# A decoder block on one core: the edge between self-attention and cross-attention is taken out

**Profile.** The page is one execution under the profiler, slowest core; times in us unless marked ns, Lnnn a source line. Parts: engine busy times, 40 slices in busy tenths (PEclk is TensorE's granted clock), DMA queues, the critical chain, the costliest instruction groups (busy, mean ns, idle before and its releaser), DMA issues.

```text
span 670.9 us, 11711 instructions
## 1 busy us (share of the span) xinstructions
PE 607.0 (90%) x4571; PEld 445.2 (66%) x4571; DVE 499.6 (74%) x806; ACT 323.3 (48%) x766; POOL 212.4 (32%) x191
## 2 busy tenths in 40 slices
PE   5999999999999996769997999999999999979753
PEld 5699967876778663349897596784876858635321
DVE  0897899899989886652663847969869699676574
ACT  1677665576566666512513053352731636434333
POOL 3133442442053013036072514445136342020110
PEclk9999999999999998879998999999999999998986
DMA  8978491362245724035010101010010100000000
GB/s 293 420 186 209 110 212 48 101 151 59 93 87 117 221 86 117 10 119 92 1 49 19 30 14 36 1 48 1 23 43 0 47 18 3 17 0 17 0 16 31
DMA packets 40271, 52.74 MB, mean 79 GB/s; under 512 B 25994, under 2 KB 30737, under 8 KB 38681
## 3 DMA queue, kind: packets, MB, share of 16 engines
q1 hardware_dynamic: 32729, 34.71, 17.5%
q0 software_dynamic: 7488, 17.29, 10.5%
HBM read 43.46 MB, written 4.16 MB: 71 GB/s over the span
## 4 chain that ended last, share of the span: by engine, by line
PE 45%; DVE 8%; ACT 2%; issue 1%; POOL 0%; DVEq 0%
PE ring L1249 12%; PE ring L1178 6%; PE ring L1266 4%; PE s_ps L1217 4%; PE ring L1184 3%; PE ring L1165 3%; PE ring L1240 3%; PE ring L1286 3%; PE s_ps L1212 2%; PE ring L1200 1%; PE ring L1195 1%; PE ring L1229 1%; DVE w_in L85 1%; DVE hq L90 1%; PE ring L1274 1%
## 5 line engine op out<-in xcount | busy, mean ns | idle before, releaser
L645 PE MATMUL proj_ps<-x_t,w_in 128*128 128x224 f32 x512 | 107.9, 365 | 7.3 <-DMA w_in<-in_w_qk 7.2
L257 POOL DMA_INDIRECT rows_kv<-key_table,row_idx x64 | 63.0, 984 | 146.1 <-PE ring L1240 92.3
L645 PEld LDWEIGHTS proj_ps<-x_t,w_in 128*128 128x128 f32 x512 | 96.3, 194 | 11.2 <-issue 7.2
L1249 PE MATMUL ring<-w_in,oc_t 128*128 128x512 f32 x224 | 97.3, 592 | 0.0
L842 ACT ACTIVATE prob<-score_ps,smax 112x112 f32<-112x112 f32 x256 | 65.9, 367 | 53.0 <-DVE smax L921 53.0
L1249 PEld LDWEIGHTS ring<-w_in,oc_t 128*128 128x128 f32 x224 | 42.3, 190 | 50.6 <-issue 50.2
L1120 POOL TENSOR_TENSOR w_in<-w_in,up 128x1024 f32<-128x1024 f32 (+1 forms) x12 | 24.7, 2080 | 93.5 <-ACT w_in L1413 93.5
L921 DVE TENSOR_REDUCE smax<-score_ps 112x8 f32<-112x896 f32 x32 | 34.8, 1088 | 17.6 <-PE score_ps L666 17.3
L1519 DVE SCALAR_TENSOR_TENSOR xprob<-outside,s_ps 112x512 f32<-112x512 bf16 x16 | 10.3, 683 | 48.3 <-PE s_ps L1217 48.3
L1347 ACT ACTIVATE q_n<-ring 128x448 f32<-128x448 f32 x32 | 17.0, 573 | 46.2 <-PE ring L1184 46.2
L928 DVE TENSOR_REDUCE ssum<-prob 112x8 f32<-112x896 f32 x32 | 34.3, 1071 | 4.1 <-ACT prob L842 4.1
(11 more groups left out here) (174 smaller groups left out, 1284.7 us busy)
## 6 DMA issues: line engine op xcount, KB each, us to landing
rows_kv<-in_ctx_t SPq DMA_DIRECT2D x8, 750.0 KB, 5.5
w_in<-in_w_o SPq DMA_DIRECT2D x4, 1024.0 KB, 5.2
w_in<-in_w_qk SPq DMA_DIRECT2D x3, 1024.0 KB, 13.4
raw<-in_w_down POOLq DMA_DIRECT2D x4, 704.0 KB, 7.4
key_table<-key_rows POOLq DMA_DIRECT2D x8, 281.2 KB, 7.0
x_t<-in_x_t SPq DMA_DIRECT2D x4, 448.0 KB, 5.1
x_all<-in_x SPq DMA_DIRECT2D x1, 1792.0 KB, 10.0
out<-x_all SPq DMA_DIRECT2D x7, 256.0 KB, 2.0
```

The lines of the kernel that those rows point to most:

```text
L257: pool.indirect_dma_start(rows_kv[half][:, t, :], None, table[:], bass.IndirectOffsetOnAxis(row_idx[:, b * NT + t:b * NT + t + 1], 0))\
L645: mm = pe.matmul(r[:, i * 2 * T:(i + 1) * 2 * T], wqk[:, j, 2 * e + i, c, :], x_t[pair % 2][:, c, :], start=(c == 0), stop=(c == DC - 1))
L1249: mm = pe.matmul(r[:, :], oc_t[:, h, at:at + P], wvo[:, h, :], start=(h == 0), stop=(h == NH - 1))
```

**Starting point.**

| | before |
|---|---|
| median time of three runs | 672.11 us |
| the profiled execution's own time | 672.7 us |
| its span | 670.9 us |
| TensorE (PE) busy | 607.0 us, 90% |
| VectorE (DVE) busy | 499.6 us, 74% |
| ScalarE (ACT) busy | 323.3 us, 48% |
| PE busy and granted clock, 260 to 270 us | 7.26 us, 0.66 |
| 270 to 280 us | 6.43 us, 0.83 |
| 280 to 290 us | 8.18 us, 1.00 |
| 290 to 300 us | 4.92 us, 0.66 |
| 300 to 310 us | 10.00 us, 1.00 |

**Task.**

```python
x = _layernorm(x + attn(x))        # 16 heads: (softmax(q1 k1) - lam * softmax(q2 k2)) v, then o_w
x = _layernorm(x + xattn(x, ctx))  # compressed keys kv_c = ctx W_kvc, queries through W_dq, W_uq, W_qr (rotary);
                                   # a query sees only the 9 keys that end at its seg_id; then W_uv, W_o
x = _layernorm(x + ffn(x))         # gate, up and down with fp8 rounding of weights and of activations
```

**Modification.** There is one block now, so that the engines don't meet between the parts. The first five tiles of x are normalised in the steps 28 and 29. The first queries of the cross-attention are computed between the pieces of work on the last heads. The last three pieces of w_down, with their scaling, rounding and turning, and the products O13, O14 and O15 move behind the edge, the transpose of the weights' scales into the first batch; the first two rotations of gathered keys and the load of W_qr move ahead of it. PSUM and SBUF buffers are placed in another order, so that the early work finds its place, and the names of the first part's ring get a prefix. Those placements, the renaming and the helpers that only moved are left out here.

```diff
         wuv_t = early.rearrange("p (h n) -> p h n", h=NH)
+        block = top.enter_context(nc.Block())
         with ExitStack() as st:
...
                 return ("M", ()) if i == 4 else None
+            NORM_AT = STEPS - 4
             BEHIND = {1: 6, 2: 5}
...
                     put("J", (NF - 2,), "D")
-            put("S", (), "A")
-            put("O", (13,), "A")
-            put("O", (14,), "A")
-            put("J", (NF - 1,), "D")
-            put("O", (15,), "A")
+            LATE_PIECES, LATE_O = range(STEPS - 1, STEPS + 2), range(13, NH)
             assert STEPS + 2 == len(pieces.pieces)
...
                         sp.dma_start(wuv_t, a["w_uv_t"]).then_inc(wuv_in, 16)
-                    turn_piece(s)
-                sp.wait_ge(drain_act, drains_until(place["S", ()])[1])
-                sp.dma_start(scales[:], scale_rows[:]).then_inc(scales_out, 16)
+                    if s not in LATE_PIECES:
+                        turn_piece(s)
             @block.gpsimd
...
                         join_heads(NF - 2)
-                pieces.scales(pe, bank("S")).then_inc(fill, 1)
-                turn(STEPS - 1)
-                join_values(13)
-                join_values(14)
-                heads_out(STEPS - 1)
-                join_heads(NF - 1)
-                join_values(15)
             @block.scalar
...
-                    pieces.scale(act, s + 1)
...
+                    if s + 1 not in LATE_PIECES:
+                        pieces.scale(act, s + 1)
                     front = in_front(s)
...
                             store_product(h)
-                act.activation(scale_rows[:], drain("S")[0:2 * FC + DC, 0:P], ACT.Copy).then_inc(drain_act, 1)
-                store_att(STEPS - 1)
-                norm_deviation(act, 0, 0)
-                store_product(13)
-                store_product(14)
-                store_heads(STEPS - 1)
-                pieces.scale(act, STEPS + 1)
-                norm_deviation(act, 0, 1)
-                store_product(15)
+                    if s == NORM_AT:
+                        norm_deviation(act, 0, 0)
             @block.vector
...
                     top(s)
-                    round_piece(s)
-                    pieces.inverse(dve, s + 1)
+                    if s not in LATE_PIECES:
+                        round_piece(dve, s)
+                    if s + 1 not in LATE_PIECES:
+                        pieces.inverse(dve, s + 1)
                     combine(s)
...
                         add_y(*front[1])
-                round_piece(STEPS)
-                norm_variance(dve, 0)
-                pieces.inverse(dve, STEPS + 1)
+                    if s == NORM_AT:
+                        norm_variance(dve, 0)
+                    if s == NORM_AT + 1:
+                        normalise_tiles(dve, 0, 0, x_ready)
                 add_y(NF - 2)
-                normalise_x(dve, 0, 0)
-                add_y(NF - 1)
-                norm_variance(dve, 1)
-                normalise_x(dve, 0, 1)
-                round_piece(STEPS + 1)
         xq_s = keep("xq_s", [P, NF])
...
                 if b < 0:
-                    return (("XT", "A"), ("QC", "A"), ("QR", "DD"), ("QN", "AAAA"), ("KT", "AAA"),
-                            ("XT1", "A"), ("QC1", "A"), ("QR1", "DD"), ("QN1", "AAAA"))
+                    return (("XT", "A"), ("O13", "A"), ("QC", "A"), ("QR", "DD"), ("J", "D"), ("QN", "AAAA"),
+                            ("KT", "AAA"), ("XT1", "A"), ("O14", "A"), ("O15", "A"), ("QC1", "A"), ("QR1", "DD"),
+                            ("QN1", "AAAA"))
                 if b == B:
...
                         ("G1", "DD" * ffn), ("G2", "DD" * ffn), ("Y", "D" * join), ("QR", "DD" * ahead),
-                        ("QN", "AAAA" * ahead), ("HT1", "AA" * (b == LAST)), ("DN1", "D" * (b == LAST)))
+                        ("QN", "AAAA" * ahead), ("S", "A" * (b == 0)), ("HT1", "AA" * (b == LAST)), ("DN1", "D" * (b == LAST)))
             place, drained_by = {}, ""
...
                 return ring[:, (place[b, name] + k) % RING, :]
-            block = st.enter_context(nc.Block())
             @block.sync
             def _(sp):
+                for half in range(2):
+                    sp.wait_ge(table_out[half], 8 * B)
+                sp.wait_ge(mean_stored, 16 * B)
                 sp.dma_start(wqr[:], a["w_qr"]).then_inc(wqr_in, 16)
+                for p in LATE_PIECES:
+                    pieces.turn(sp, p, gate_w, up_w, down_w)
+                sp.wait_ge(drain_act, drains_until(place[0, "S"])[1])
+                sp.dma_start(scales[:], scale_rows[:]).then_inc(scales_out, 16)
                 sp.wait_ge(scales_out, 16)
...
                                  rows.unsqueeze(0).broadcast_to([P, *rows.shape])).then_inc(scales_in, 16)
-                for p in (STEPS, STEPS + 1):
-                    pieces.turn(sp, p, gate_w, up_w, down_w)
                 out_rows = out.rearrange("b t d -> (b t) d")
...
                                            ALU.mult).then_inc(hid_set, 1)
+                rotate_keys(pool, 0)
                 gather_keys(pool, 1)
-                rotate_keys(pool, 0)
                 rotate_keys(pool, 1)
...
                         pe.wait_ge(drains[who], value)
+                    elif n < HG:
+                        pe.wait_ge(prob_exp, STEPS)
+                    else:
+                        pe.wait_ge(ab_act, ab_drained_by.count("A"))
+                        pe.wait_ge(ab_dve, ab_drained_by.count("D"))
                     return ring_bank(b, name, k)
...
                     r = bank(b, name)
+                    pe.wait_ge(x_ready, tile + 1)
                     for c in range(DC):
...
                     mm.then_inc(fill, 1)
+                def join_values(h):
+                    pe.matmul(bank(-1, f"O{h}"), wuv_t[:, h, :], wvo[:, h, :], start=True, stop=True).then_inc(fill, 1)
+                def join_last_heads():
+                    pe.wait_ge(o_out, STEPS)
+                    r, at = bank(-1, "J"), P * LAST_F % O_RING
+                    for j in range(NJ):
+                        mm = pe.matmul(r[:, :], o_t[:, j, at:at + P], w_out[:, j, :], start=(j == 0), stop=(j == NJ - 1))
+                    mm.then_inc(fill, 1)
                 turn_x(-1, "XT", 0)
+                join_values(13)
+                turn(pe, STEPS - 1)
+                pe.wait_ge(xwq_in, 16)
                 make_qc(-1, "QC", 0, (-1, "XT"))
+                heads_out(pe, STEPS - 1)
                 pe.wait_ge(wqr_in, 16)
-                make_queries(-1, "QN", "QR", "QC")
+                make_queries(-1, None, "QR", "QC")
+                join_last_heads()
+                make_queries(-1, "QN", None, "QC")
                 turn_keys(-1, 0)
                 turn_x(-1, "XT1", 1)
+                join_values(14)
+                join_values(15)
                 scores(-1, 0, (-1, "QR"))
...
                         make_queries(b, "QN", "QR", "QC")
+                    if b == 0:
+                        pieces.scales(pe, bank(b, "S")).then_inc(fill, 1)
                     if b == B:
...
                                        ACT.Copy).then_inc(drain_act, 1)
+                def store_product(h):
+                    store(-1, f"O{h}", 0, wvo[:, h, :])
+                act.wait_ge(mean_stored, 16 * B)
                 store_x(-1, "XT", 0)
+                store_product(13)
+                store_att(act, STEPS - 1)
                 store_qc(-1, "QC")
+                store_heads(act, STEPS - 1)
                 store_queries(-1, "QN")
+                pieces.scale(act, STEPS - 1)
                 store_keys(-1)
                 store_x(-1, "XT1", 1)
+                store_product(14)
+                store_product(15)
+                pieces.scale(act, STEPS)
                 store_qc(-1, "QC1")
...
                 store_queries(-1, "QN1")
+                pieces.scale(act, STEPS + 1)
+                norm_deviation(act, 0, 1)
                 for b in range(B):
...
                         store_queries(b, "QN", (1, 2, 3))
+                    if b == 0:
+                        act.wait_ge(fill, filled(b, "S"))
+                        act.activation(scale_rows[:], ring_bank(b, "S")[0:2 * FC + DC, 0:P],
+                                       ACT.Copy).then_inc(drain_act, 1)
                 store_hidden(LAST, HT_CHUNKS, "HT1")
...
                 window(0)
+                pieces.inverse(dve, STEPS - 1)
                 rotary_queries(-1, "QR")
+                add_last_y()
+                norm_variance(dve, 1)
+                round_piece(dve, STEPS - 1)
                 shift(0)
+                round_piece(dve, STEPS)
+                rotary_queries(-1, "QR1")
+                normalise(0)
                 window(1)
-                normalise(0)
-                rotary_queries(-1, "QR1")
+                round_piece(dve, STEPS + 1)
+                normalise_tiles(dve, 0, 1, x_ready)
                 for b in range(B):
```

(100 more changed lines are left out.)

126 lines of the change are left out of this document (44 added, 82 removed).

**Outcome.** New time over old: 0.9849, so faster.

The changed kernel takes 662.25 us (median of 4 runs, 661.47 to 664.8) against 672.11 us: a ratio of 0.9849 with a 95% interval of 0.9826 to 0.9872, and 9.9 us less by the medians. (The ratios in this document come with their intervals from the runs of both kernels and differ a little from the quotient of two medians, which is 0.9853 here.) The profiled execution of it was its slowest, 664.8 us, so the two traces differ by only 7.9 us.

The account below looks back on a forecast made before the run. The prediction held the kernel bound by TensorE almost everywhere, but waiting at a lower clock around the block edge; 9 + 1.5 = 10.5 us saved took 672.1 to 661.5 us, 8 times in 10 between 657.5 and 666.0.

Parts of the forecast that it names:

- The edge gains 9 us, 39 stay: From the sixth tile's output projection to the first transposed probabilities: 48.0 us before, 9 us saved, 39 left.
- The idle at the edge goes, and the lower clock behind it with it: TensorE around the block edge: idle of some 8 us goes, about 1 us of waits stays; lower clock gives 2 us.
- Ahead of the edge shorter stalls, less an added normalisation: 1.5 us net: Last steps: most of one stall (4.34 or 3.06 us) goes, against a 2.37 us normalisation and table changes; 1.5 us gained.
- Behind the edge the chain of VectorE that holds the next probabilities is the same, and the scale transpose falls into its wait: First batch after the edge: VectorE's chain unchanged, scale transpose hidden in that wait; no gain or loss counted.
- The moved pieces are not due until the fourth batch: The three moved pieces, after the edge: not needed before the fourth batch; no cost counted.
- The slower end: Last steps: added VectorE and ScalarE work holds every queue, the six-bank ring stops TensorE; 676 us, slower at 0.03.
- the three places: The edge (9 us saved), the steps ahead of it (1.5 us net) and the first batch behind it (unchanged).

**Why the prediction was right in its sum, and where it was wrong.**

The main cause of the 9.9 us is the end of the wait at the edge between self-attention and cross-attention. TensorE stood 4.71 us there, 2.80 until the last tiles of x were normalised and 1.91 until VectorE had rounded one more piece of the weights and all engines had met, and then ran at about half its speed (the first q_c, the product of x with W_dq, 3.74 us against 1.95). The stretch around the edge, from the end of the sixth tile's output projection to the first transposed probabilities, fell from 47.98 to 37.78 us. With the last heads done first and the first x transpose made to wait for the last tiles' normalisation, it took 49.63 us, with an idle of 5.61 us and q_c at 3.73 us, and the kernel 673.72 us, no faster than before. With the heads first and no such wait it was 39.89 and 664.84 us. The meeting of the engines by itself was not put back.

The prediction was 661.5 us, and 662.25 were measured. Its steps:

- **The edge gains 9 us, 39 stay.** It gained 10.2, 37.8 stayed. The idle time was right (6.9 us where 7 were forecast); the lower clock was put too low, at 2 us, where TensorE's busy time fell by 3.3 (2.3 of them in the first x transposes and the first q_c). Finishing the heads first costs 2.1 us of the gain, so computing the first queries between the heads is the smaller part; the larger is that x no longer waits.
- **The idle at the edge goes, and the lower clock behind it with it.** Both went. Idle and clock don't always go together, though: the wait of 5.61 us brought the lower clock back (0.90 over the stretch), but a single wait of 3.62 us put in front of the first x transpose left q_c at 1.95 us and made the stretch 3.66 us longer. Whether 4.71 us of idle alone would have cost the clock is not shown.
- **Ahead of the edge shorter stalls, less an added normalisation: 1.5 us net.** By the two traces this term was too large: 0.61 us came. The square root in the steps changes ScalarE's table there and back, and from the scores of step 29 to those of step 30 it took 8.83 us instead of 7.26; the next two stretches gained 0.77 and 1.42. One trace doesn't fix this size: in the changed kernel and the five runs that leave these steps as they are, the way from step 28 to the edge took 38.49 to 40.69 us, against 41.30 before. Moving the pieces paid: with one of them back that way took 3.18 us longer and the kernel 666.59 us.
- **Behind the edge the chain of VectorE that holds the next probabilities is the same, and the scale transpose falls into its wait.** This step failed: the first batch, from its q_c to the fourth x transpose, took 2.42 us longer. The scale transpose takes the bank that the first half of the rotary queries frees, so the probabilities wait for the second half, 1.64 us more. And the chain is not the same: the second square root, moved between the first exponential and the second, makes ScalarE load the exponential's table again (1.28 us), the exponential comes 1.4 us later, and the chain ends 0.72 us later. (VectorE's multiplication ran beside GpSimd's rotation of keys in both kernels, 1.65 us before and 2.30 after.) Moving only the scale transpose brought the probabilities 2.02 us forward but the stretch to 25.14 us only, as its second half then ran at a granted clock of 0.62; with only the square root and the normalisation behind it moved out, and the last heads first in both, it took 24.82 us against 24.86. Both moved gave 655.5 us and a stretch of 19.44 us, where 25.73 were measured and 23.31 before; it fell below the 23.31 as the rotation began 3.7 us later than before and hardly slowed VectorE's chain any more (the multiplication and the three mask operations behind it 4.37 us instead of 7.22).
- **The moved pieces are not due until the fourth batch.** From the fourth x transpose to the last batch both traces have 234.47 us.
- **The slower end**, that every queue is held behind the added work ahead of the first softmax, didn't come: the edge has 0.75 us of idle left.

So the three places give 8.4 us in the two traces where 10.5 were forecast (672.1 less 10.5 is 661.6, not 661.5). That the time came so near is in part luck: the edge gave 1.2 us more than forecast, the steps ahead of it 0.9 less, the first batch 2.4 less, and the 1.5 us from 8.4 to the 9.9 between the medians are traced to no place that was changed. The profiled execution of the changed kernel was the slowest of its four, and its tail took 1.6 us more than that of before with the same instructions.

The Trainium skill, "ScalarE: Activation LUTs", section "What ACT_TABLE_LOAD costs", puts a change of table set at about 1283 ns for the load and 1380 ns for a drain, 2.66 us in all. The trace agrees on the load, 1.28 us, but the load starts 0.01 us behind the store in front of it and the exponential 0.02 us behind the load, with no drain to be seen; the measurement decides. The Trainium skill, "SBUF — State Buffer", section "Who interferes with whom", says that a VectorE instruction with two inputs in SBUF contends with a GpSimd instruction that reads SBUF. That agrees with the multiplication's 2.30 us beside the rotation and 1.23 us without it.

**What to carry to other kernels.**

Where two phases meet, look for the slowest small chain that must end before the next phase's first product (here a last tile's normalisation): what it costs is its idle and the slower products behind it, and starting the next phase on an older tile takes both away. When an operation moves, check which function ScalarE runs before and after its new place, and which ring bank it now takes: moving a square root from between two exponentials and one small transpose with its loads, both together, was worth over 6 us here, and either alone left its stretch within 0.6 us. A chain that just misses a deadline can pay more than its delay: behind idles of 3.11 and 1.43 us the key transposes here took 1.92 us instead of 1.04.

**What the runs showed of the hardware.**

- The clock doesn't follow the length of the last idle alone: 3.62 us at the edge left it at full speed, while in the first batch idles of 3.11 and 1.43 us were followed by key transposes at 1.92 us, which took 1.04 in the run with the scale transpose and the square root both moved ahead, where TensorE stood for 0.97 us at most ahead of them. What decides between them was not isolated.
- A load of ScalarE's table costs what it delays. In the kernel before, the load after the second square root ran from 319.21 to 320.49 us, and the exponential behind it still waited for VectorE and began at 320.84. In the changed kernel the load ran from 332.33 to 333.61 with the exponential's input ready, and the exponential came 1.4 us later in its batch.
- The last 70-odd us, from the last batch's probabilities to the end, took 71.4 to 74.7 us in eight traces of the same instructions. The rows show the clock falling at different places: these are the stretches from 40 to 48 us behind those probabilities, in the changed kernel

```profile
628.37:636.37 8.00, 6.33 (x19) 2.15 (x18) 5.80 (x13) 3.08 (x5) 0.00 (x0) 0.52 0.09 33
```

and with the transpose of the scales moved ahead of the first batch

```profile
628.03:636.03 8.00, 6.75 (x33) 2.97 (x32) 6.58 (x12) 3.15 (x5) 0.17 (x1) 0.94 0.09 33
```

A change of some 2 us is thus better read in its own stretch of the trace than in the total. The single wait of 3.62 us shows it too: its stretch grew by 3.66 us and the median by 9.1.
